# Four graph layers on one core: neighbour rows by way of DRAM, squares in one pass, small steps moved off VectorE, and the recurrent unit computed transposed

**Trace summary.** One profiled execution on the slowest core, in us unless ns is written; L12 is line 12 of the kernel. 1 busy time (PEld: TensorE's weight loads), 2 busy tenths in 40 slices (PEclk: granted clock), 3 DMA queues, 4 the chain that ended last, 5 costly groups with the idle time before them and its releaser, 6 DMA issues. The chain is left out here.

```text
span 882.7 us, 22629 instructions
## 1 busy us (share of the span) xinstructions
PE 809.8 (92%) x8265; PEld 721.6 (82%) x8296; DVE 765.8 (87%) x1852; ACT 476.6 (54%) x1012; POOL 382.3 (43%) x333
## 2 busy tenths in 40 slices
PE   0579899999999999999999999999999999999834
PEld 0569789999898989899898989899898989988624
DVE  3747589999989899999999899998999899898966
ACT  0444556566565756566565756566565746545431
POOL 3223243635535454635535454634535454625232
PEclk9889999999999999999999999999999999999967
DMA  6110101002020201102020201102020200000000
GB/s 169 60 60 3 60 1 61 2 2 73 1 73 2 74 1 21 54 1 74 1 74 1 74 1 23 52 2 74 1 74 1 73 2 14 2 1 14 1 13 25
DMA packets 29112, 29.02 MB, mean 33 GB/s; under 512 B 2302, under 2 KB 20682, under 8 KB 28874
## 3 DMA queue, kind: packets, MB, share of 16 engines
q1 hardware_dynamic: 29002, 27.58, 10.1%
HBM read 23.38 MB, written 4.19 MB: 31 GB/s over the span
## 5 line engine op out<-in xcount | busy, mean ns | idle before, releaser
L1773 DVE SCALAR_TENSOR_TENSOR S<-nei,hx,adj_on 128x512 bf16<-128x512 f32 x256 | 185.2, 787 | 8.2 <-ACT nei L762 7.4
L1052 PEld LDWEIGHTS psum<-g,aT 128*128 128x128 f32 x1024 | 121.2, 195 | 13.8 <-issue 13.3
L1052 PE MATMUL psum<-g,aT 128*128 128x128 f32 x1024 | 121.7, 278 | 1.7 <-DVE g L1575 1.5
L1299 PEld LDWEIGHTS psum<-gp,S 128*128 128x128 bf16 x3072 | 100.7, 98 | 16.5 <-issue 11.4
L485 POOL TENSOR_TENSOR ln_rs<-ln_ve,half_pow 128x4 f32<-128x4 f32 x64 | 71.8, 1122 | 96.3 <-DVE ln_ve L1517 93.7
L1299 PE MATMUL psum<-gp,S 128*128 128x66 bf16 x3072 | 105.8, 195 | 7.6 <-DVE S L1773 5.1
L548 POOL TENSOR_TENSOR gp<-gf,gp 128x1056 bf16<-128x1056 f32 x16 | 35.3, 2206 | 135.1 <-ACT gp L783 135.1
L954 PE MATMUL psum<-c_hi,w_hi 128*128 128x258 f32 (+1 forms) x272 | 81.6, 300 | 0.0
L956 PE MATMUL psum<-c_hi,w_lo 128*128 128x258 f32 (+1 forms) x272 | 76.7, 282 | 0.0
L955 PE MATMUL psum<-c_lo,w_hi 128*128 128x258 f32 (+1 forms) x272 | 76.4, 281 | 0.0
L568 POOL TENSOR_TENSOR fm<-ue,fm 128x512 f32<-128x512 f32 x16 | 24.4, 1526 | 105.0 <-DVE ue L1816 104.9
(11 more groups left out here) (235 smaller groups left out, 2298.3 us busy)
## 6 DMA issues: line engine op xcount, KB each, us to landing
a_nat<-in_adj_dram SPq DMA_DIRECT2D x16, 1024.0 KB, 6.1
x_in<-in_x_dram SPq DMA_DIRECT2D x16, 256.0 KB, 6.2
out_dram<-fm SPq DMA_DIRECT2D x16, 256.0 KB, 2.3
ker_kadj<-in_L_gnn_conv_w_dram SPq DMA_DIRECT2D x1, 1088.0 KB
rz<-in_L_gnn_w_ih_dram SPq DMA_DIRECT2D x1, 384.0 KB
gf<-in_L_gnn_w_hh_dram SPq DMA_DIRECT2D x1, 192.0 KB
q<-in_L_gnn_W_dram SPq DMA_DIRECT2D x2, 64.0 KB, 5.5
aB<-in_L_gnn_a_dram SPq DMA_DIRECT2D x1, 128.0 KB
```

What stands on the lines that cost most here:

```text
L1052: ins = pe.matmul(bank(at)[:, t * P:(t + 1) * P], aT[b][:, j, t * P:(t + 1) * P], g[:, j, :], start=(j == 0), stop=(j == T - 1), skip_grou ...
L1299: ins = pe.matmul(dst, S[i % 2][:, j, tn * P:(tn + 1) * P], gp[p][:, j, i, :, :].rearrange("p s c -> p (s c)"), start=(j == 0 and p == 0), ...
L1773: ins = dve.scalar_tensor_tensor(out=S[i % 2][:, j, :], in0=nei[:, i, :], scalar=hx[:, j, D + i:D + i + 1], in1=adj_on[b][:, j, :], op0=AL ...
```

**Starting point.**

- time, median of 3 (lowest to highest): 886.21 us (885.92 to 888.04)
- profiled execution: its own time; span: 884.51 us; 882.7 us
- TensorE matmul (PE) busy: 809.8 us, 92%
- TensorE weight load (PEld) busy: 721.6 us, 82%
- VectorE (DVE) busy: 765.8 us, 87%
- ScalarE (ACT) busy: 476.6 us, 54%
- GpSimd (POOL) busy: 382.3 us, 43%
- DMA queue, share of 16 engines: 10.1%

**Task.**

```python
# L2 on h = relu(layernorm(x)); hc = h transposed to (features, nodes)
x_conv = relu(bn2(conv17(relu(bn1(conv1(hc))))) + hc).T
s = h @ w_se.T + b_se                       # 3 columns
sq = sum(s * s)
dist = sq[:, None] + sq[None, :] - 2 * s @ s.T
x_nmp = (exp(-dist) * adj) @ relu(h @ w_msg.T + b_msg)
gi = concat([x_conv, x_nmp]) @ w_ih.T + b_ih   # 256 -> 3*128
gh = h @ w_hh.T + b_hh                         # 128 -> 3*128
r = sigmoid(gi_r + gh_r);  z = sigmoid(gi_z + gh_z)
n = tanh(gi_n + r * gh_n)
x = x + (1 - z) * n + z * h
# L3 on h = relu(layernorm(x)), per head, hw = h @ W
e = leaky_relu(e_i[:, None] + e_j[None, :], 0.2)
x = x + softmax(where(adj > 0, e, -9e15)) @ hw
```

**Change tried.** The diff does these things:

- The recurrent unit is transposed: for each of the gates r, z, n a 128x128 weight block stands and 512 node columns move. That gives 27 matmuls of 512 columns a graph. The biases go into ScalarE's activations; gates, reset, blend work on 128x512 once a graph; the result is turned back by four transposes (`turn_x3`).
- The neighbour rows: `do_ei` becomes four transposes of `hx`'s score columns; the 8x512 result is stored to DRAM, and four broadcasting DMAs load each head's row into `nei`. The selecting matmuls and copies go.
- The squares: `s_sq` is split into high and low parts at partitions 0 and 32, so that one fp32r matmul takes both (`rest_sq` on VectorE makes the low part).
- Off VectorE: the adjacency's row sums go to ScalarE (`degrees`), the layer norm's epsilon, minus and shift to GpSimd, and the clipped exponents to ScalarE (`exp_e`).
- Banks, waits and the order in every engine's `turn` are set anew; `hT2` has two buffers, and the residual addition on GpSimd (`residual2`) goes into `add2`.

```diff
+    row_dram = nc.dram_tensor("row_dram", [GRAPHS, HEADS, N], F32, kind="Internal").ap()
...
-            def gru_part(q, t, at, hi, lo, i, last=False):
-                dst = bank(GRU_BANK[t])[:, at:at + 3 * D]
-                c = slice(t * P, (t + 1) * P)
-                wh = w_hi[:, i:i + 3, :].rearrange("p a o -> p (a o)")
-                wl = w_lo[:, i:i + 3, :].rearrange("p a o -> p (a o)")
-                pe.matmul(dst, hi[:, c], wh, start=False, stop=False, skip_group_check=True)
-                pe.matmul(dst, hi[:, c], wl, start=False, stop=False, skip_group_check=True)
-                return pe.matmul(dst, lo[:, c], wh, start=False, stop=last, skip_group_check=True)
...
-                pe.matmul(bank(GRU_BANK[t]), ones3[:, :], br[:, :], start=True, stop=False, skip_group_check=True)
-                gru_part(q, t, D, h2_hi, h2_lo, 7)
...
+            C_SLOT, N_SLOT, H_SLOT = (2, 3, 1), (5, 6, 4), (7, 8)
+            def do_gru_h(q, k):
...
+                split_mm(bank(GRU_BANK[k]), w_hi[:, H_SLOT[k], :], w_lo[:, H_SLOT[k], :], h2_hi[:, :], h2_lo[:, :],
+                         True, False).then_inc(gru_h, 1)
...
+            def turn_x3(q):
...
+                for t in range(T):
+                    ins = pe.transpose(bank(X3_BANK)[:, t * P:(t + 1) * P], zd[:, t, :], ident[:, :])
...
-                pe.matmul(bank(S_BANK), neg_sq[:, :], s_sq[:, :], start=False, stop=True, skip_group_check=True
+                pe.matmul(bank(S_BANK), neg_sq[:, :], sq_parts[:, :], start=False, stop=True, skip_group_check=True
...
-                pe.matmul(bank(EI_BANK), w_ei[:, :], hT[3][:, :], start=True, stop=True, skip_group_check=True
...
+                for t in range(T):
+                    ins = pe.transpose(bank(EI_BANK)[0:2 * HEADS, t * P:(t + 1) * P], hx[:, t, D:WX], ident[:, :])
...
-                pe.matmul(bank(ROW_BANK[i]), sel[:, i, :], eh[:, :], start=True, stop=True, skip_group_check=True
-                              ).then_inc(ei_rows, 1)
...
-                act.activation(nei[:, i, :], bank(ROW_BANK[i]), ACT.Copy).then_inc(nei_ok, 1)
...
+                sp.dma_start(row_dram[q], eh[HEADS:2 * HEADS, :]).then_inc(rows_stored, 16)
...
+                sp.dma_start(nei[:, i, :], row_dram[q, i].partition_broadcast(P)).then_inc(nei_ok[i], 16)
...
-                dve.tensor_reduce(rowsum[:, :], a_nat[:, :, :], AX.X, ALU.add).then_inc(rowsum_ok, 1)
...
+                    act.activation(summed[:, :], a_nat[:, t, :], ACT.Copy, accum_out=rowsum[:, t:t + 1]
+                                   ).then_inc(rowsum_ok, 1)
...
-                dve.tensor_scalar(ln_ve[i][:, :], ln_mv[i][:, :, 1], LN_EPS, None, ALU.add).then_inc(ln_ve_ok[i], 1)
...
+                pool.tensor_tensor(ln_ve[i][:, :], ln_mv[i][:, :, 1], eps_col[:, :], ALU.add).then_inc(ln_ve_ok[i], 1)
...
-                dve.tensor_scalar(ex[:, 2, :, :], z[:, :, :], 0.8, 0.0, ALU.mult, ALU.min)
...
+                act.activation(steps[:, 0, :, :], z[:, :, :], ACT.Relu, scale=-0.8)
...
+            def rest_sq(q):
+                dve.wait_ge(s_sq_ok, q + 1)
+                dve.tensor_tensor(sq_parts[32:64, :], s_sq[32:64, :], sq_parts[32:64, :].bitcast(F32), ALU.subtract
...
+            def blend(q):
+                dve.wait_ge(zd_ok, q + 1)
+                dve.scalar_tensor_tensor(out=zd_row, in0=zd_row, scalar=0.5, in1=nn_row,
+                                         op0=ALU.mult, op1=ALU.add).then_inc(blend_ok, 1)
...
-                dve.scalar_tensor_tensor(out=x3[b][:, :, :], in0=zd[:, :, :], scalar=0.5, in1=x2[b][:, :, :],
-                                         op0=ALU.mult, op1=ALU.add).then_inc(x3_ok, 1)
+                dve.tensor_tensor(x3[b][:, :, :], tiles(bank(X3_BANK)), x2[b][:, :, :], ALU.add).then_inc(x3_ok, 1)
```

More of the change, by code:

```diff
@@ L50, in build_gnn @@
         psum = ctx.enter_context(nc.psum_tensor("psum", [P, 8, N], F32))
-        A_BANK = (7, 1, 6, 1)
-        H_BANK = (7, 4, 0, 7)
-        LIN_BANK = (5, 4, 6)
+        A_BANK = (1, 0, 7, 4)
+        H_BANK = (0, 2, 5, 1)
+        LIN_BANK = (0, 6, 4)
         AGG_BANK = (1, 0)
[L55 to L64, removed]
+        S_BANK, CONV1_BANK = 2, 5
+        ODD_BANK, EVEN_BANK = 7, 5
+        DIST_BANK = (0, 2, 0, 3)
+        NMP_BANK = 5
+        GRU_BANK = (4, 6, 1)
+        HN_BANK, X3_BANK = 3, 6
+        HX_BANK = (6, 0)
+        EI_BANK, GUARD_BANK, MEAN_BANK = 3, 6, 2
+        ALL_BANK = (3, 1)
+        HEAD_BANK = (2, 4, 6, 5)
         def bank(i):
@@ L136, in build_gnn @@
         h = [h_light, h_light, sb("h2", [P, T, D]), sb("h3", [P, T, D])]
-        hT = [hT_light, hT_light, sb("hT2", [P, N]), sb("hT3", [P, N])]
+        hT = [hT_light, hT_light, None, sb("hT3", [P, N])]
+        hT2 = [sb(f"hT2_{i}", [P, N]) for i in range(2)]
         ln_st = [sb(f"ln_st{i}", [P, T, 6]) for i in range(4)]
@@ L141, in build_gnn @@
         ln_rs = [sb(f"ln_rs{i}", [P, T]) for i in range(4)]
+        ln_ng = [sb(f"ln_ng{i}", [P, T]) for i in range(4)]
         ln_nm = [sb(f"ln_nm{i}", [P, T]) for i in range(4)]
@@ L180, in build_gnn @@
         hx = sb("hx", [P, T, WX])
-        eh = sb("eh", [P, N], F32R)
+        eh = sb("eh", [2 * HEADS, N])
         nei = sb("nei", [P, HEADS, N])
-        mx = sb("mx", [P, 1])
-        mxd = sb("mxd", [P, HEADS])
+        mx = sb("mx", [2 * HEADS, 1])
+        mxd = sb("mxd", [2 * HEADS, HEADS])
         z = sb("z", [P, T, HEADS])
-        ex = sb("ex", [P, 4, T, HEADS])
+        ex = sb("ex", [P, T, HEADS])
+        steps = sb("steps", [P, 2, T, HEADS])
         ee = sb("ee", [P, 4, T, HEADS])
@@ L227, in build_gnn @@
         ln_rs_ok = [sem(f"ln_rs_ok{i}") for i in range(4)]
+        ln_ng_ok = [sem(f"ln_ng_ok{i}") for i in range(4)]
         ln_nm_ok = [sem(f"ln_nm_ok{i}") for i in range(4)]
@@ L283, in build_gnn @@
         c_lo_ok = sem("c_lo_ok")
-        gru = sem("gru")
-        rz_ok = sem("rz_ok")
+        gru_h = sem("gru_h")
+        gru_n = sem("gru_n")
+        gru_c = sem("gru_c")
+        reset_ok = sem("reset_ok")
+        update_ok = sem("update_ok")
+        ghn_ok = sem("ghn_ok")
         q1_ok = sem("q1_ok")
@@ L298, in build_gnn @@
         ei_lin = sem("ei_lin")
-        eh_hi_ok = sem("eh_hi_ok")
         eh_ok = sem("eh_ok")
-        ei_rows = sem("ei_rows")
-        nei_ok = sem("nei_ok")
+        rows_stored = sem("rows_stored")
+        nei_ok = [sem(f"nei_ok{i}") for i in range(HEADS)]
         mx_ok = sem("mx_ok")
@@ L419, in _ @@
                 load(bse[32 * q:32 * q + SE, :], b_se.unsqueeze(1))
[L420 to L423, removed]
+            for k in range(3):
+                load(gate_b[:, 0, k:k + 1], b_ih[k * P:(k + 1) * P].unsqueeze(1))
+                load(gate_b[:, 1, k:k + 1], b_hh[k * P:(k + 1) * P].unsqueeze(1))
             def next_graph(q):
                 sp.wait_ge(a_turned, 4 * q)
-                sp.wait_ge(rowsum_ok, q)
+                sp.wait_ge(rowsum_ok, 4 * q)
                 fetch(q, q % 2)
@@ L438, in turn @@
                     next_graph(g + 2)
+                if there(g - 1):
+                    rows_out(g - 1)
+                    rows_in(g - 1, 0)
+                    rows_in(g - 1, 1)
+                    rows_in(g - 1, 2)
+                    rows_in(g - 1, 3)
             run(turn)
@@ L469, in _ @@
             for q in range(3):
-                pool.memset(ones3[32 * q:32 * q + 1, :], 1.0)
-                ins = pool.memset(neg_sq[0:SE, 32 * q + 3:32 * q + 5], -1.0)
+                for k in range(2):
+                    ins = pool.memset(neg_sq[32 * k:32 * k + SE, 32 * q + 3:32 * q + 5].bitcast(F32), -1.0)
             ins.then_inc(set_pool, 1)
@@ L620, in turn @@
                     weigh_f(g - 1)
+                if there(g - 2):
+                    fallback(g - 2)
             run(turn)
@@ L685, in square_s @@
                 act.wait_ge(lr_ok, 2 * q)
-                act.activation(s_sq[:, :], bank(S_BANK), ACT.Square, bias=bse[:, 0:1]).then_inc(s_sq_ok, 1)
+                act.wait_ge(dist, 4 * q)
+                act.activation(sq_parts[:, :], bank(S_BANK)[0:64, :], ACT.Square, bias=bse[0:64, 0:1])
+                act.activation(s_sq[32:64, :], bank(S_BANK)[32:64, :], ACT.Square, bias=bse[32:64, 0:1]
+                               ).then_inc(s_sq_ok, 1)
             def sides(q):
@@ L725, in relu_conv, with gate, take_ghn @@
                 act.wait_ge(u_ok, q + 1)
-                act.wait_ge(gru, 4 * q)
+                act.wait_ge(gru_c, 3 * q)
                 act.activation(by_parity(c_hi[:, :]), u, ACT.Relu).then_inc(c_hi_ok, 1)
[L729 to L733, removed]
+            def gate(q, k):
+                act.wait_ge(gru_c, 3 * q + k + 1)
+                act.wait_ge((q1_ok, zd_ok)[k], q)
+                act.activation(rz[:, k, :], bank(GRU_BANK[k]), ACT.Tanh, bias=half_b[:, k:k + 1], scale=0.5
+                               ).then_inc((reset_ok, update_ok)[k], 1)
+            def take_ghn(q):
+                act.wait_ge(gru_h, 3 * (q + 1))
```

(146 more changed lines are left out.)

649 lines of the change are left out of this document (289 added, 360 removed).

**After the run.** Run time went down by 5.7%.

The kernel after the change takes 836.42 us (median of 4 runs, 833.22 to 837.49) against 886.07 us before: a ratio of 0.9434, 95% interval 0.9409 to 0.9458. The profiled execution took 835.68 us, its span is 833.9 us, 48.8 us shorter than before.

What follows compares the result with a forecast made beforehand. TensorE, busy 99.4 of 100 us, was taken to bound the kernel: net 5.1 us a graph over 16 graphs, 82 us, gives 804 us; 1 us a graph for closer waits makes 822 us, between 798 and 854.

Steps and rivals of the forecast that it cites:

- The price of a matmul: TensorE, recurrent unit: a fixed part in each matmul, so 27 of 512 columns replacing 36 of 384 plus biases save 3.1 us a graph.
- The additions: TensorE: turning x3 back adds four transposes, 1.2 us a graph; the scores' transposes cost about what their fp32 matmul did.
- VectorE must make room, and does: VectorE sheds row sums (2.3 us), clipped exponents (1.3) and small steps, ending near 42 us a graph, under TensorE's 45.
- The allowance for new waits: 1 us a graph left for closer waits in the recurrent unit's chain, with VectorE's mask work between its steps.
- The start: Before the steady stretch: little gain was expected of the start and the end.
- The other side: Gates' chain or rows through DRAM late, TensorE idling 6 us a graph, about 900 us; chance of slower 0.08.

**Why the forecast time held and its sum did not.**

The forecast was 822 us, between 798 and 854: TensorE, the fullest engine, was to save 82 us of matmuls (5.1 us a graph), less some 18 for closer waits. It is 836.4 us, 49.7 less than before where 64 were forecast. That TensorE's list sets the time was right. Both terms of the sum were too large and partly cancelled, and 5.6 us came from the start, where little was expected; so that the time lies within the range is in part luck.

**The main cause.** TensorE's list got 2.9 us shorter for a graph, and the turn of the pipeline, from one graph's squares to the next one's, follows it, from 49.69 to 46.83 us, with no matmul waiting in the steady stretch of the changed kernel. The fifteen turns between the first graph's squares and the last one's make 41.6 of the 48.8 us by which the profiled execution got shorter. In a turn 1.15 us come from the four selecting matmuls, 0.43 from the scores, 0.52 from the squares, 0.86 from the recurrent unit less 0.44 for its turn back, and 0.43 from a wait for GpSimd that went; all else takes 0.1 more. Of these, runs bear out the recurrent unit's part and the selecting matmuls'; the scores, the squares and the wait are read from the two traces alone.

**The price of a matmul was wrong.** The prediction took busy time over count, 0.337 us for 384 columns and 0.394 for 512, and read a fixed part from it by which fewer and longer matmuls win 3.1 us a graph. What stands ahead of it, that busy time over count is the pace, does not hold for groups that alternate. From one start to the next it is 0.175 and 0.233 us, in the ratio of the columns. Old and new form move the same 13,824 columns; only the four bias matmuls go, at 0.22 us each, 0.9 us a graph. With the old shapes and the biases back in the changed kernel the time was 849.2 us, 12.8 more, and the turn 0.88 us longer; the predicted price would have made it 50 us in all. The same mistake made 2.3 us of the selecting matmuls' 1.15, and 1.0 of the squares' 0.5; for the squares the row's ten matmuls are also those of five graphs and were divided by four. So standing weights by themselves won nothing on TensorE: the headline of the change is worth 0.4 us of the 2.9 there, from the biases less the turn back.

**The additions were too dear.** The turn back was put at 1.2 us a graph; it takes 0.44. The row it came from held two turnings a graph, and its busy time again counted tails. The scores were called even and save 0.43.

**"VectorE must make room, and does"** was right as a total: VectorE went from 94 to 88 of 100 us, 41 us a graph where 42 were forecast. What counts as well is where in its list the room is. With the rows through DRAM alone, the kernel before took 880.5 us: 6 us of the 18 that TensorE's list lost. Taking VectorE's row sums away besides gave 881.7, reorderings of the lists at the turn's end without that 882.5 and 883.9, both together 883.9. When two steps were then moved, with no work changed, out of the 17.5 us of VectorE's list between the convolution's sums and the recurrent unit's gates, TensorE's waits for the gates went, the steady turn fell from 49.55 to 48.5 us and the time to 874.6. So, as those waits have it, with the rows' saving it was that stretch of VectorE's, whose gates free TensorE's banks, that held the turn. The change has the adjacency, the value weighing and the convolution's even half ahead of that point and the gates in two wide steps; that this arrangement as a whole is what lets all 2.9 us through is argued from these runs, as the recurrent unit's vector side was not run alone.

**The allowance for new waits** (1 us a graph) was not needed: no matmul waits in the steady stretch. That it could have been is shown by the row sums put back on VectorE at the turn's end: 857.9 us, with TensorE waiting 0.8 us in each turn for VectorE and 0.75 in nearly each for ScalarE. The same work early in the turn gave 839.6 us.

**The start** was forecast as hardly changed and gave 5.6 us: the first squares come at 58.8 and not at 64.4 us. With the row sums on VectorE at the turn's end they came at 65.4, early in the turn at 61.2, so VectorE's list while the weights are set up bears on it; how the 5.6 us divide is not shown.

**The other side**, rows or gates that come late and 900 us, did not occur: rows land 3.7 us after issue, and the masks waited for none.

**What to carry to other kernels.**

Price a pipelined engine's instructions from start to start in the timeline, in the stretch where they run, and read two neighbours of different kinds together; durations, and the busy time of a group that alternates with others, hold a tail that the next one hides. Where the engine in front is nearly full and the second one is too, a saving on one may come through only when no stretch of the other's list between two hand-overs fills what is left of the turn: look for that stretch by the waits that appear when the first engine gets faster. Here a step of 2.3 us cost 1.6 us of every turn or 0.4 by its place in an in-order list, so try moving it before taking it away.

**What the runs showed of the hardware that was not expected.**

TensorE showed 99.4 of 100 us busy in the kernel before while it still had a wait of 0.4 us in every turn: an instruction's modelled tail (0.16 us at either width) covers short gaps, so "full" is only known from start to start. An fp32 matmul of 128 columns ahead of an fp32r one of 512 shows 0.03 us to the next start in place of its usual 0.11, and the fp32r one 0.31 to 0.32 in place of 0.23: together what the two take apart, so this change of kind costs nothing. A bias matmul (bf16, 512 columns) shows 0.04 us and its successor 0.36 in place of 0.18, so such pairs are to be read together.
